# A perceiver on one core: where the causal bias of the wide attention is added

### What does this kernel compute?

```python
def relative_causal(scores):
    L = scores.shape[-1]
    d = jnp.clip(jnp.arange(L)[:, None] - jnp.arange(L)[None, :], 0, L - 1)
    return jnp.take_along_axis(scores, d[None, None, :, :], axis=-1)
w = qkv * (3.0 * x * h * n) ** (-0.25)
q, k, v = jnp.einsum('bsx,xAnh->Abnsh', input, w)
q = q + q_bias[:, None, :]
a = jnp.einsum('bnqh,bnkh->bnqk', q, k) * h ** (-0.5)
sins = jnp.asarray(np.sqrt(2.0) * sinusoid_embedding(s, FREQS, MAX_PERIOD))
emb = jnp.einsum('sf,fnh->nsh', sins, positional * FREQS ** (-0.5))
pos_scores = jnp.einsum('bnqh,nvh->bnqv', q, emb) * h ** (-0.5)
a = a + relative_causal(pos_scores)
mask = jnp.tril(jnp.ones((s, s), dtype=bool))
a = jax.nn.softmax(jnp.where(mask, a, NEG_INF), axis=-1)
o = jnp.einsum('bnqk,bnkh->bqnh', a, v).reshape(b, s, n * h)
out = o @ (out_kernel * (fan_in * fan_out) ** (-0.25)) + out_bias
```

### What was edited?

VectorE adds the causal bias, kept in SBUF as float32, to the scores as it takes them out of PSUM into `probs`, and takes maximum and subtraction from there; the two products of identity and bias go, and the first position product of a bank starts it. A semaphore of its own, `w_taken`, frees the score banks after the add, where before the subtraction freed them. The multiplications of the first half of the positions stand between the scaling of the first head and that of the second. The bfloat16 copy of the bias and its cast on GpSimd are left out. A mask semaphore of the cross attention is shared by both layers (not shown in the diff).

```diff
--- before.py
+++ after.py
...
@@ -1087,6 +1087,8 @@
     act_done, dve_done = c.sem("w_act_units"), c.sem("w_dve_units")
     act_moved, dve_moved = c.sem("w_act_moved"), c.sem("w_dve_moved")
     scores_done, max_done, shifted = c.sem("w_scores_done"), c.sem("w_max_done"), c.sem("w_shifted")
+
+    taken = c.sem("w_taken") if positions else shifted
     exp_done, sum_done, inv_done = c.sem("w_exp_done"), c.sem("w_sum_done"), c.sem("w_inv_done")
     probs_ready, turned = c.sem("w_probs_ready"), c.sem("w_turned")
     pt_moved = [c.sem("w_pt_moved0"), c.sem("w_pt_moved1")]
@@ -1189,7 +1191,7 @@
                 for h in range(heads):
                     if n == 0:
                         pe.wait_ge(act_moved, unit_act * (g0 + g) + 1)
-                        wait_free(pe, shifted, heads * (g0 + g) - 1 + h)
+                        wait_free(pe, taken, heads * (g0 + g) - 1 + h)
                     else:
                         pe.wait_ge(act_moved, unit_act * (g0 + g) + 3 + h)
                     rows = slice(h * S, (h + 1) * S)
@@ -1222,12 +1224,10 @@
             pe.wait_ge(act_moved, unit_act * (g0 + g + 1))
             if positions:
                 pe.wait_ge(dve_moved, unit_dve * (r0 + g + 1))
-            wait_free(pe, shifted, heads * (g0 + g))
+            wait_free(pe, taken, heads * (g0 + g))
             banks = [c.psum[:, SCORE_BANK + h, :] for h in range(heads)]
             if positions:
-                for h in range(heads):
-                    pe.matmul(banks[h].rearrange("p (t k) -> p t k", t=TT), c.identity_bf[:],
-                              bc(positions.causal[:], 1, TT), start=True, stop=False, skip_group_check=True)
+
                 for t in range(TT):
                     if t == TT - 1:
                         before_last_key()
@@ -1236,7 +1236,7 @@
                             at = t * P + half * S
                             pe.matmul(banks[h][half * S:(half + 1) * S, t * S:(t + 1) * S],
                                       r_g[slot][:, h, at:at + S], positions.key[:],
-                                      start=False, stop=False, skip_group_check=True)
+                                      start=(t == 0), stop=False, skip_group_check=True)
             for t in range(TT):
                 for h in range(heads):
                     rows = slice(h * S, (h + 1) * S)
@@ -1359,11 +1359,14 @@
             for sem, value in scratch_free:
                 dve.wait_ge(sem, value)
 
-        def move_units(g, slot):
-            dve.wait_ge(act_done, unit_act * (g0 + g) + 1)
-            dve.tensor_copy(v_bias[slot][:], bias[slot][:, 2:3]).then_inc(v_bias_copied, 1)
+        def move_units(g, slot, halves=range(NH)):
+            if 0 in halves:
+                dve.wait_ge(act_done, unit_act * (g0 + g) + 1)
+                dve.tensor_copy(v_bias[slot][:], bias[slot][:, 2:3]).then_inc(v_bias_copied, 1)
             for u in range(unit_dve):
                 n, h = divmod(u, 2)
+                if n not in halves:
+                    continue
                 dve.wait_ge(dve_done, unit_dve * (r0 + g) + u + 1)
                 dve.tensor_tensor(r_g[slot][:, h, n * BANK:(n + 1) * BANK].rearrange("p (b q) -> p b q", q=S),
                                   c.psum[:, POSITION_BANK[n] + h, :].rearrange("p (b q) -> p b q", q=S),
@@ -1374,6 +1377,10 @@
             src = c.psum[:, SCORE_BANK + h, :].rearrange("p (t k) -> p t k", t=TT)
             n = heads * (g0 + g) + h + 1
             dve.wait_ge(scores_done, n)
+            if positions:
+                dve.tensor_tensor(probs[h][:], src, bc(positions.causal[:], 1, TT), ALU.add).then_inc(taken, 1)
+                dve.wait_ge(taken, n)
+                src = probs[h][:]
             dve.tensor_reduce(neg_max[:, h, :], src, AX.X, ALU.max, negate=True).then_inc(max_done, 1)
             dve.wait_ge(max_done, n)
             dve.tensor_tensor(probs[h][:], src, bc(neg_max[:, h, :], 2, S), ALU.add).then_inc(shifted, 1)
@@ -1400,10 +1407,14 @@
         def body(pair, last=False):
             for slot in range(2):
                 g = 2 * pair + slot
+
+                more = not (last and slot == 1)
                 softmax_tail(g, 0)
+                if more and positions:
+                    move_units(g + 1, 1 - slot, [0])
                 softmax_tail(g, 1)
-                if not (last and slot == 1):
-                    move_units(g + 1, 1 - slot)
+                if more:
+                    move_units(g + 1, 1 - slot, [1] if positions else range(NH))
                     softmax_head(g + 1, 0)
                     softmax_head(g + 1, 1)
                 move_o(g, slot)
@@ -1468,31 +1479,25 @@
     o8 = c.sb("a0_o", [P, groups, T], F32, scope)
     pos.query = c.sb("a0_query", [P, S], F32, scope)
     pos.key = c.sb("a0_key", [P, S], F32, scope)
-    pos.causal = c.sb("a0_causal", [P, S], BF16, scope)
-    causal32 = c.sb("a0_causal32", [P, S], F32, scope)
+    pos.causal = c.sb("a0_causal", [P, S], F32, scope)
 
     def sync(sp):
         sp.wait_ge(x_ready, TT * norm_use)
         weights.dma(sp, pos.query[:], dram["pos_query"])
         weights.dma(sp, pos.key[:], dram["pos_key"])
-        weights.dma(sp, causal32[:], dram["causal"])
+        weights.dma(sp, pos.causal[:], dram["causal"])
         weights.dma(sp, bo[:], bc(dram["L0_attn_out_bias"], 0, P))
         weights.dma(sp, wo[:], dram["L0_attn_out_kernel"].rearrange("(k p) n -> p k n", p=P))
 
-    def gpsimd(pool):
-        weights.wait(pool)
-        pool.tensor_copy(pos.causal[:], causal32[:]).then_inc(prepared, 1)
-
     def vector(dve):
         weights.wait(dve)
 
-    prep.sync, prep.gpsimd, prep.vector = sync, gpsimd, vector
-    ready = [*feat_ready(c, norm_use),
-             (prepared, 1), (weights.sem, weights.total)]
+    prep.sync, prep.vector = sync, vector
+    ready = [*feat_ready(c, norm_use), (weights.sem, weights.total)]
     early = (2, 3)
 
     def before_last_turn(pe):
-        pe.wait_ge(prepared, 2)
+        pe.wait_ge(prepared, 1)
         pe.wait_ge(c.sem("w_o_moved"), 2 * (groups - 1))
         early_products(c, pe, o8, groups, wo, early)
 
@@ -1504,10 +1509,11 @@
     scaling = Stage()
 
     def gpsimd(pool):
+        weights.wait(pool)
         pool.tensor_scalar(wo[:], wo[:], out_scale, None, ALU.mult).then_inc(prepared, 1)
 
     scaling.gpsimd = gpsimd
-    out = out_projection(c, norm_use, out_use, o8, groups, wo, weights, [done, (prepared, 2)], bo, early)
+    out = out_projection(c, norm_use, out_use, o8, groups, wo, weights, [done, (prepared, 1)], bo, early)
 
     early_loads = Stage()
     early_loads.sync, core.first.sync = core.first_loads, core.more_loads
```

More of the change, by code:

```diff
@@ L711, in cross_attention @@
     mask_is_pad = layer == "L1"
-    mask_in, mask_ready = c.sem(f"{layer}x_mask_in"), c.sem("x_mask_ready")
+    mask_in, mask_ready = c.sem("x_mask_in"), c.sem("x_mask_ready")
     ctx_in = [c.sem("ctx_in0"), c.sem("ctx_in1")]
@@ L902, in vector @@
     def vector(dve):
-        dve.wait_ge(mask_in, 16)
+        dve.wait_ge(mask_in, 16 * (use + 1))
         if mask_is_pad:
```

### What does the profiler show before the change?

The page is one execution under the profiler, slowest core; times in us unless marked ns, Lnnn a source line. Parts: engine busy times, 40 slices in busy tenths (PEclk is TensorE's granted clock), DMA queues, the critical chain, the costliest instruction groups (busy, mean ns, idle before and its releaser), DMA issues.

```text
span 856.9 us, 19381 instructions
## 1 busy us (share of the span) xinstructions
PE 746.4 (87%) x7548; PEld 570.0 (67%) x7548; DVE 549.0 (64%) x1242; ACT 381.0 (44%) x993; POOL 289.5 (34%) x334
## 2 busy tenths in 40 slices
PE   4899998699999988997679999779999878867997
PEld 2688887567788767666547766564778643636886
DVE  5587777635544652999648888667368652347577
ACT  1467666123332321565357777503345532322453
POOL 3656575281111500210245555310545203300351
PEclk9999999899999999999899999969979987977899
DMA  4401130110002110032001116100000000000011
GB/s 156 148 28 38 40 133 6 38 46 23 23 24 62 37 51 1 25 86 86 13 26 39 38 39 188 44 1 0 1 1 0 1 1 1 20 1 1 12 44 49
DMA packets 26044, 33.66 MB, mean 39 GB/s; under 512 B 3809, under 2 KB 17265, under 8 KB 25970
## 3 DMA queue, kind: packets, MB, share of 16 engines
q1 hardware_dynamic: 25970, 32.63, 12.3%
HBM read 31.55 MB, written 1.05 MB: 38 GB/s over the span
## 4 chain that ended last, share of the span: by engine, by line
PE 59%; DVE 21%; ACT 13%; issue 5%; POOL 1%; DMA 1%; DVEq 0%; ACTq 0%; SPq 0%; POOLq 0%
ACT L1p L879 7%; PE psum L339 6%; PE psum L72 5%; PE psum L1211 5%; PE psum L73 5%; PE psum L74 5%; PE psum L1182 3%; PE psum L810 3%; PE psum L1858 3%; PE psum L800 2%; PE psum L1757 2%; PE psum L823 2%; PE psum L1237 2%; PE psum L1196 2%; PE psum L1245 1%
## 5 line engine op out<-in xcount | busy, mean ns | idle before, releaser
L879 ACT ACTIVATE L0p<-psum,L0nm 128x256 f32<-128x256 f32 x128 | 59.0, 473 | 42.2 <-DVE L0nm L913 42.2
L879 ACT ACTIVATE L1p<-psum,L1nm 128x256 f32<-128x256 f32 x128 | 58.9, 472 | 32.3 <-DVE L1nm L913 32.3
L1556 POOL TENSOR_TENSOR n_qd<-q_feat,head_rows 128x512 f32<-128x512 f32 x32 | 34.0, 1084 | 52.2 <-PE psum L1586 30.7
L913 DVE TENSOR_REDUCE L1nm<-psum 128x1 f32<-128x256 f32 (+1 forms) x96 | 42.9, 503 | 6.0 <-PE psum L800 5.9
L1377 DVE TENSOR_REDUCE a_nm<-psum 128x8 f32<-128x512 f32 x16 | 11.0, 686 | 53.3 <-PE psum L1245 53.3
L290 PE MATMUL psum<-identity,xn_tok 128*128 128x128 f32 x80 | 18.3, 423 | 29.9 <-DVE xn_tok L241 29.9
L913 DVE TENSOR_REDUCE L0nm<-psum 128x1 f32<-128x256 f32 (+1 forms) x96 | 42.9, 503 | 1.4 <-PE psum L800 1.4
L290 PEld LDWEIGHTS psum<-identity,xn_tok 128*128 128x128 f32 x80 | 16.2, 224 | 31.6 <-DVE xn_tok L241 19.6
L2438 DVE SCALAR_TENSOR_TENSOR x_tok<-psum,m_prob,x_tok 128x256 f32<-128x256 f32 x64 | 26.9, 474 | 13.4 <-PE psum L74 13.4
L1136 POOL TENSOR_TENSOR a_w_high<-ahead_ctx,ones 128x512 fp32r<-128x512 f32 x7 | 9.1, 1296 | 73.7 <-DMA ahead_ctx<-in_L_attn_pos 73.7
L1211 PEld LDWEIGHTS psum<-ahead_ctx,a_xp 128*128 128x128 f32 x256 | 29.2, 192 | 6.3 <-issue 3.2
(11 more groups left out here) (332 smaller groups left out, 2300.4 us busy)
## 6 DMA issues: line engine op xcount, KB each, us to landing
L0ctx<-in_ctx SPq DMA_DIRECT2D x16, 256.0 KB, 2.6
ahead_ctx<-in_ctx SPq DMA_DIRECT2D x16, 256.0 KB, 2.7
L1ctx<-in_ctx SPq DMA_DIRECT2D x16, 256.0 KB, 2.6
ahead_ctx<-in_L_attn_w SPq DMA_DIRECT2D x8, 385.5 KB, 2.9
f_raw<-in_w_t SPq DMA_DIRECT2D x8, 256.0 KB, 3.4
x_tok<-in_x SPq DMA_DIRECT2D x2, 512.0 KB, 4.8
a_wo<-in_L_attn_out_kernel SPq DMA_DIRECT2D x1, 1024.0 KB, 7.1
m_up_raw<-in_L_ffn_W SPq DMA_DIRECT2D x8, 128.0 KB, 2.2
```

The costliest lines, as they stand in the source:

```text
L879: ins = act.activation(probs[slot][:, i, :], c.psum[:, i, 0:NKV], ACT.Exp, bias=neg_max[:, slot, i:i + 1], accum_out=row_sum[:, slot, i:i ...
L913: dve.tensor_reduce(neg_max[:, n % 2, low:high], c.psum[:, low:high, 0:NKV], AX.X, ALU.max, negate=True).then_inc(max_done, 1)
L1556: pool.tensor_tensor(q_diag[half][:, m, :, :], bc(q_scaled[:, m, bass.ds(S * b, S)], 1, 8), bc(c.head_rows[:], 2, S), ALU.mult).then_inc(d ...
```

### How fast was the old version?

| | us |
|---|---|
| median of 3 runs (858.6 to 861.24) | 859.61 |
| profiled execution | 858.78 |
| its span | 856.9 |
| TensorE busy | 746.4 (87%) |
| VectorE busy | 549.0 (64%) |
| ScalarE busy | 381.0 (44%) |
| GpSimd busy | 289.5 (34%) |
| mean granted TensorE clock | 0.948 of full speed |

### Did it help?

The edit cost 1.4% of the run time.

| | before | after |
|---|---|---|
| median, us (lowest to highest) | 860.27 (858.6 to 861.24), 4 runs | 872.25 (867.39 to 878.39), 4 runs |
| profiled execution, us | 858.78 | 878.39 |
| its span, us | 856.9 | 876.6 |
| mean granted TensorE clock | 0.948 | 0.939 |

Ratio 1.0145, 95% interval 1.0078 to 1.0212: slower by 12 us, where 7.0 was forecast, and outside the range. The four runs of the changed kernel lie 11 us apart; those of the kernel before 2.6 us.

The account below looks back on a forecast made before the run. The prediction took a chain through VectorE and ScalarE, from scores to the next key product, to bound the stage. Added 11.7 us, less 3.9 for products and 0.8 allowance, gave 7.0 slower: 866.7 us, range 863.0 to 870.5.

Parts of the forecast that it names:

- the two products: Identity-and-bias products on TensorE, removed by the change: 0.43 to 0.59 us saved in each of 8 groups, 3.9 us in all.
- the longer ring of the forecast: Between a group's scores and the next key product: one more VectorE operation before each maximum, 11.7 us added, net 7.0 slower.
- a lower clock after longer waits: TensorE waiting longer could also lower its clock; held by the top of the range, 870.5 us.
- a ring: Scores, maximum and subtraction twice on VectorE, second exp and query move on ScalarE, then key product: 277.60 to 281.64 us.
- both adds: VectorE operations of 128x512 ahead of each maximum: 0.73 us each with semaphore step, 1.46 us a group, 11.7 in all.
- allowance of 0.8 us for slack in some groups: In some groups TensorE reaches the key product a little after the query move; estimated 0.8 us off the loss.
- net of 7.0 us: Whole kernel: 11.7 us added by the adds, less 3.9 for the products and a 0.8 allowance; slower.
- moving half of the multiplications of positions ahead of the second scaling: On VectorE in each group: shifts only work that has slack, so no time was counted for it.
- the slack that the prediction saw there: VectorE's position multiplications around the second scaling were said to have time to spare; no size given.
- the pricing of the subtraction: VectorE's subtraction of the row maximum, 128x512, after the scores: taken at 0.70 us.

### Why the prediction came out too low

The change makes VectorE add the causal bias as it copies the scores from PSUM into SBUF, in place of two TensorE products a group. The forecast was 7.0 us slower, 863.0 to 870.5 us; measured were 12 us (ratio 1.0145, 1.0078 to 1.0212), 872.3 us.

**The main cause of the loss beyond the forecast is a collision that the prediction did not count with.** The stage of the change, the first self attention up to its output projection, took 17.4 us more in the profiled execution. Some 7 us of that are the longer ring of the forecast; the other 10 us are this collision and the lower clock that came with it. As the add leaves the scores in SBUF, the subtraction of the row maximum has both of its inputs there, and it is held up by GpSimd operations that run at the same time. In the trace of the changed kernel six of 16 subtractions took 0.9 to 4.1 us in place of 0.69, together 7.3 us, with GpSimd's split of the next weights or its 5.4 us scaling of the output weights beside each. Two different remedies gave one answer. With the add written back into PSUM, so that the subtraction has one SBUF input, the kernel took 860.5 us. With everything on VectorE left alone and the GpSimd work made to wait until the subtractions were done, it took 860.1 us. In both every subtraction takes 0.69 us and the stage is 10 us shorter than in the changed kernel (166.8 and 166.5 us against 176.7). The medians lie 12 us below the changed kernel's. Stage and median need not agree to the microsecond, as the clock of later work moves the median (below). The Trainium skill, page SBUF — State Buffer, section Who interferes with whom, states the rule: a VectorE instruction with two SBUF inputs contends with a GpSimd instruction that reads SBUF, and one with at most one SBUF input (outside the two-port modes) does not. By that rule, the traces agree: subtraction and row-sum scaling were stretched, to 0.9 to 4.9 us, while the add from PSUM (mean 687 ns) and the maximum from SBUF (mean 686 ns) never were. Where a subtraction began first, by 0.14 us, it kept 0.69 us, and GpSimd's operation took 1.71 us in place of 1.28.

**The clock followed the waits.** TensorE waited 15.9 us for the query in the changed kernel against 8.4 us with the late GpSimd work, and its granted clock fell to 1.2 GHz in two stretches among the groups that the kernel before does not have, once inside a wait of 5.0 us. That cost 3.5 us more. (The prediction had named a lower clock after longer waits and kept the top of its range, 3.8 us above the forecast, for it.) With the collisions gone and waits of up to 2.5 us left, the clock stayed at 2.4 GHz from 190 to 322 us. From the first to the last group's scores the changed kernel took 10.8 us more than the one with the late GpSimd work: 7.3 of collisions and 3.5 of clock. That the longer waits caused the low stretches is argued from the order of events, not tried by itself.

**Step by step.** The prediction said that TensorE, though busy, stands in a ring: scores, two times maximum and subtraction, exp, move of the query, key product. Right: both adds stand in the chain of waits of the changed kernel in each of the 8 groups, and adding them to the old kernel with its products kept lengthened a group by 1.44 us, where 1.46 was forecast. It gave the two products 3.9 us in all. Nearly right: leaving them and the bias out brought 3.5 us (ratio 0.9954, 0.9937 to 0.9971). Its allowance of 0.8 us for slack in some groups was not tried by itself. Its net of 7.0 us is what the stage shows once the collisions are away: 7.2 and 7.6 us more than before. (By its own terms the sum is 859.6 + 7.0 = 866.6 us, 0.1 below the 866.7 that it gives; nothing hangs on that.) It said that moving half of the multiplications of positions ahead of the second scaling changes nothing. Undoing that left the loss in place (869.9 us). In the old order the slack that the prediction saw there is not always enough: in the old kernel with the adds, one row-sum scaling of 4.9 us, beside GpSimd's addition of the output bias to the tokens, held the positions back and with them TensorE, for 3.1 us. **The step that failed** is the pricing of the subtraction: it was kept at 0.70 us, the duration of the old one that read PSUM. The subtractions took 1.15 us in the mean and 4.07 at the most, 7.3 us more in all than at 0.69. The signs were there. The diff showed `src = probs[h][:]` in front of it; the old trace had one scaling by the row sums, with both inputs in SBUF, at 1.65 us in place of 0.69 beside a GpSimd operation; and it showed GpSimd's split of weights starting between 0.5 us ahead and 1.2 us behind the end of the scores in six groups and lasting 2.7 us, which is where the subtractions stand. The prediction counted the added operations and not what the moved operand did to the operation behind them. **A second step failed as well**, behind the first: it added the stage's loss to the device time in full. The two kernels without collisions have the 7 us in their stage and yet took 860.5 and 860.1 us in the median, 6 us below the forecast and below the range. So the forecast would have missed without the collision too.

**What stays open.** The stage is 7 us longer even without collisions, yet both kernels without them have the device time of the kernel before. In the profile with the late GpSimd work 6.5 us come back in the unchanged later stages, which took 521.6 us in place of 528.1. The clock is what differed there: TensorE was busy 7.0 us less for the same work (446.2 us against 453.2), and by the granted clock, read in windows of 1 us, it stood at 1.2 GHz for 62 us in place of 80. Over the eight kernels profiled the length of the later stages goes with that time: 80 to 83 us at the low level and 528.1 to 528.9 us long in four, 72 and 526.7 in one, 62 and 521.6 or 522.0 in two, 55 and 517.3 in one. The mean granted clock of single runs on one chip says the same: 0.938 to 0.948 in the 24 runs of the kernel before, 0.951 to 0.957 in all ten with the late GpSimd work, 0.944 to 0.962 in those with the adds in PSUM, whose times lie between 866.9 us at 0.944 and 856.4 us at 0.962. Why the clock stood low for less time was not settled. A mere shift of the later stages (early products done twice, stage 6.6 us longer) came through as 6.0 us in the median, with runs over 10 us; the adds with the products kept came through as 14.1 us in the median, and only as 8.7 us between the profiled executions. So the 12 us of the result are the stage's 17.4 us and 2.0 us ahead of it as one execution shows them, with a part given back in the other runs; the four runs are too few to divide it more finely. The changed kernel was not run again beside the two remedies; the nearest to it that was, with only the order of the positions undone and the collisions in place, took 869.9 us, 9.5 us above them.

### What carries over to other kernels?

When a change moves an operand from PSUM to SBUF, look at every later operation that reads it: an operation with two SBUF inputs had no fixed duration here while GpSimd worked (0.69 to 4.9 us), and it should either keep one operand in PSUM or have GpSimd's work placed by a semaphore where VectorE's critical chain is over. A busy TensorE is not a bound by itself; time what the chain goes through between two of its products. And if the same instructions show ends that differ by several microseconds, compare the stage that was changed in the trace beside the device time, since the clock of unchanged stages can cover an effect of 7 us, as in the two kernels without collisions.

### What was not expected of the hardware?

- A VectorE operation of 0.69 us with both inputs in SBUF took 1.7 us beside a 1.3 us GpSimd operation that began 0.1 us ahead of it, and 4.07 us beside one of 5.38 us. Beside one of 1.29 us that began 0.76 us ahead (287.50 against 288.26 us) it took 1.07 us. So it is held for much of what is left of the other. When it began first, by 0.14 us, it kept 0.69 us and the GpSimd operation took 1.71 us in place of 1.28. Beside the one of 5.38 us (a multiplication by a constant, 128x2048) it ended 1.2 us ahead of that one's recorded end; beside an addition of two tensors of 4.52 us, begun 0.16 us ahead, it took 4.91 us and ended 0.55 us behind it. One that began 4.07 us behind the start of the 5.38 us multiplication kept 0.69 us.
- Adding in place in PSUM costs no more than adding into SBUF: 694 ns and 687 ns for 128x512.
- The unchanged later stages took 517.3 to 528.9 us in eight profiled executions of eight kernels, with no instruction of them different, and the more of it at 1.2 GHz (55 to 83 us) the longer. Device times of one kernel spread by 10 us; those of the kernel before lay within 2.6 us in its first four runs, 5.3 us in 24 later ones and 7.7 us in 13 more.
